# A GRU with a ternary feed-forward layer: the last pass's rows by DMA, and GpSimd's state sum behind DVE's next input

**Profiler page.** The page is one execution under the profiler, slowest core; times in us unless marked ns, Lnnn a source line. Parts: engine busy times, 40 slices in busy tenths (PEclk is TensorE's granted clock), DMA queues, the critical chain, the costliest instruction groups (busy, mean ns, idle before and its releaser), DMA issues.

```text
span 251.0 us, 7979 instructions; the slowest of 8 cores (245.8 to 251.0 us)
## 1 busy us (share of the span) xinstructions
PE 171.6 (68%) x3232; PEld 115.6 (46%) x3232; DVE 169.1 (67%) x476; ACT 148.1 (59%) x397; POOL 104.9 (42%) x222
## 2 busy tenths in 40 slices
PE   0099987695687887776776677685347617976790
PEld 0034334344466665665655566574336414333250
DVE  0004376788668887887878888658656764889941
ACT  2003655477677777876567787446677744768710
POOL 0001123444244435555555555346883811566200
PEclk9999999999999999999999999799997775999798
DMA  5999999200000255310004547100000000000011
GB/s 121 302 336 328 347 332 232 93 4 0 4 3 3 97 201 206 99 81 3 3 9 166 170 170 206 51 3 3 1 3 1 3 0 0 0 0 5 0 42 50
DMA packets 6586, 23.06 MB, mean 92 GB/s; under 512 B 512, under 2 KB 1416, under 8 KB 5392
## 3 DMA queue, kind: packets, MB, share of 16 engines
q1 hardware_dynamic: 6080, 22.15, 27.3%
q10 hardware_dynamic: 464, 0.35, 0.6%
HBM read 21.98 MB, written 0.52 MB: 90 GB/s over the span
## 4 chain that ended last, share of the span: by engine, by line
DVE 28%; POOL 20%; PE 20%; issue 15%; ACT 9%; DMA 4%; POOLq 0%; DVEq 0%; SPq 0%; ACTq 0%
PE banks L628 5%; PE banks L586 5%; DMA stage<-w_ih 4%; DVE change_flat L1071 4%; POOL room_a L425 4%; POOL share_old L415 4%; PE banks L695 4%; DVE change_hi L1075 3%; POOL hcur L432 3%; DVE share_new L1056 3%; POOL base L442 2%; DVE banks L1048 2%; DVE banks L1043 2%; DVE whh_lo L1118 2%; DVE inner L1048 2%
## 5 line engine op out<-in xcount | busy, mean ns | idle before, releaser
L628 PE MATMUL banks<-whh_hi,change_hi 128*32 128x256 f16 x752 | 30.2, 281 | 46.3 <-DVE change_hi L1075 44.8
L628 PEld LDWEIGHTS banks<-whh_hi,change_hi 128*32 128x32 f16 x752 | 16.1, 97 | 58.9 <-DVE change_hi L1075 56.6
L415 POOL TENSOR_TENSOR share_old<-update,hcur 128x128 f32<-128x128 f32 x45 | 20.8, 462 | 52.0 <-ACT update L850 49.7
L586 PE MATMUL banks<-stage 128*32 128x384 f32 x320 | 30.2, 517 | 12.5 <-DMA stage<-w_ih 12.5
L848 ACT ACTIVATE reset<-banks 128x128 f32<-128x128 f32 x47 | 12.9, 276 | 42.5 <-PE banks L628 42.5
L975 ACT ACTIVATE raw<-raw,at 128x512 f32<-128x512 f32 x48 | 31.7, 710 | 0.0
L432 POOL TENSOR_TENSOR hcur<-share_new,share_old 128x128 f32<-128x128 f32 x50 | 24.3, 486 | 15.8 <-DVE share_new L1056 14.8
L968 ACT ACTIVATE scr<-raw 128x512 f32<-128x512 f32 x38 | 23.3, 618 | 0.0
L586 PEld LDWEIGHTS banks<-stage 128*32 128x32 f32 x320 | 11.0, 115 | 26.1 <-issue 25.0
L611 PE MATMUL banks<-gates,identf 128*128 128x256 f32 x60 | 22.5, 459 | 0.0
L1131 DVE TENSOR_SCALAR stage<-raw 128x512 bf16<-128x512 f32 x48 | 21.2, 442 | 0.0
(11 more groups left out here) (163 smaller groups left out, 370.7 us busy)
## 6 DMA issues: line engine op xcount, KB each, us to landing
raw<-w SPq DMA_DIRECT2D x12, 1024.0 KB, 6.5
stage<-w_ih SPq DMA_DIRECT2D x4, 768.0 KB, 13.9
stage<-w_hh SPq DMA_DIRECT2D x3, 768.0 KB, 18.7
gains<-g SPq DMA_DIRECT2D x1, 1024.0 KB, 27.5
stage<-w_hh SPq DMA_DIRECT2D x2, 384.0 KB, 20.4
stage<-x_t SPq DMA_DIRECT2D x1, 640.0 KB, 7.8
gains<-g SPq DMA_DIRECT2D x2, 256.0 KB, 26.4
stage<-x_res SPq DMA_DIRECT2D x1, 512.0 KB, 9.8
```

What stands on the lines that cost most here:

```text
L415: pool.tensor_tensor(share_old[:, :], update, before, ALU.mult).then_inc(old_done, 1)
L586: return pe.matmul(x_home(i)[tile(j), P:], xT[:, k, tile(place(i))], wih[:, k, j, :], start=(k == 0), stop=(k == KC - 1), skip_group_check ...
L628: last = pe.matmul(all_sums(t)[tile(j), HN:UPDATE, :], state[:, tile(k)], w[:, k, j, 0:2 * P], start=False, stop=False, skip_group_check=True)
```

**Old kernel.**

| | before |
|---|---|
| time, median of 3 | 253.24 us (253.18 to 253.61) |
| the profiled execution's own time | 252.9 us |
| span of its slowest core | 251.0 us (cores 245.8 to 251.0) |
| PE busy | 171.6 us (68%) |
| DVE busy | 169.1 us (67%) |
| ACT busy | 148.1 us (59%) |
| POOL busy | 104.9 us (42%) |
| the chain that ended last | DVE 28%, POOL 20%, PE 20%, issue 15%, ACT 9% |

**Reference program.**

```python
def cell(h, x):                       # GRU, 512 steps one after the other
    gi = x @ W_ih + b_ih
    gh = h @ W_hh + b_hh
    i_r, i_z, i_n = jnp.split(gi, 3, axis=-1)
    h_r, h_z, h_n = jnp.split(gh, 3, axis=-1)
    r = jax.nn.sigmoid(i_r + h_r)
    z = jax.nn.sigmoid(i_z + h_z)
    n = jnp.tanh(i_n + r * h_n)
    h_new = (1.0 - z) * n + z * h
    return (h_new, h_new)

def _rmsnorm(x, g):
    return g * (x * jax.lax.rsqrt(jnp.mean(x * x, axis=-1, keepdims=True) + EPS))
def _act_quant(x):
    scale = 127.0 / jnp.clip(jnp.max(jnp.abs(x), axis=-1, keepdims=True), 0.0001, None)
    return jnp.clip(jnp.round(x * scale), -128, 127) / scale
def _ternary_quant(w):
    s = jnp.mean(jnp.abs(w))
    return jnp.round(jnp.tanh(w / (s + EPS))) * jnp.arctanh(s)
def _linear_bit(x, w, g):
    return jnp.einsum('bsd,od->bso', _act_quant(_rmsnorm(x, g)), _ternary_quant(w))

h = gru(cond, x)
y = jax.nn.silu(_linear_bit(h, w1, g1)) * _linear_bit(h, w2, g2)
out = x + _linear_bit(y, w3, g3)
```

**Modification.** There are two parts. First, the full states of a pass stay in `states`, and in the last pass SyncE copies each state's rows by DMA, four DMAs for each span of rows, straight into `htok`; the transpositions, `hist` and ScalarE's copies go. The tokens stay unscaled: ScalarE's square takes the scale 1/H_SCALE, and GpSimd multiplies the inverse root by it, one instruction more per block. Second, for the steps with 3 <= t + 1 < 40 GpSimd's full state waits until DVE has made `change_flat` of step t + 1. The branch for unsettled starts (not taken) is changed alike and not shown.

```diff
-        hcur = sb("hcur", [P, 2, P], F32)
+        states = sb("states", [P, STEPS, P], F32)
...
-        hist = sb("hist", [P, NBLK, KC, P], F32)
...
+        def rows_of(s, j, column, row, n, part):
+            return (htok[j][column:column + n, quarter(part)],
+                    states[part * CHUNKS + row:part * CHUNKS + row + n, s, :])
+
+        ROW_LOADS = [KC * sum(j == block_of for here in SPANS for block_of, _, _, _ in here) for j in range(NBLK)]
...
+            for t in range(LAST, MAIN):
+                sp.wait_ge(h_full, t + 1)
+                for j, column, row, n in SPANS[place(t)]:
+                    for part in range(KC):
+                        sp.dma_start(*rows_of(place(t), j, column, row, n, part)).then_inc(ffn.rows_in[j], 16)
...
-            def whole_state(t):
+            def whole_state(t, behind):
                 pool.wait_ge(new_done, t + 1)
                 pool.wait_ge(old_done, t + 1)
-                pool.tensor_tensor(hcur[:, t % 2, :], share_new[:, t % 2, :], share_old[:, :], ALU.add)\
+                if behind:
+                    pool.wait_ge(flat_done, main_count.inputs(t + 1))
+                pool.tensor_tensor(states[:, place(t), :], share_new[:, t % 2, :], share_old[:, :], ALU.add)\
                     .then_inc(h_full, 1)
...
             # inv_rms
+                if width == 0:
+                    pool.wait_ge(done, 2 * j + 1)
+                    pool.tensor_tensor(st[:, j, dst + 2:dst + 3], st[:, j, dst + 2:dst + 3], INV_H, ALU.mult)\
+                        .then_inc(done, 1)
...
             # token_gains, on GpSimd and on DVE
-                pool.wait_ge(S.tok_sb, j + 1)
+                pool.wait_ge(S.rows_in[j], 16 * ROW_LOADS[j])
...
-                whole_state(t)
+                whole_state(t, BLIND <= t + 1 < LAST)
...
             # PE
-                if t > LAST:
-                    turn_rows(t - 1, main_count)
...
-                if t == TOKENS:
-                    pe.wait_ge(hist_done, FIRST_BLOCK)
-                    transpose_tokens(ffn, 0)
-            turn_rows(MAIN - 1, main_count)
             transpose_rounded(ffn, 0)
             pe.wait_ge(ffn.xqT_sb, 1)
             shift(MAIN, carry_h)
-            pe.wait_ge(hist_done, STEPS)
...
             def rest_of_ffn(S):
-                transpose_tokens(S, 1)
...
             # ScalarE
-            def take_tokens(S, j):
-                act.wait_ge(S.tok_ps, j + 1)
-                act.activation(htok[j], bank[TOK_BANK[j]][:, :], ACT.Identity, scale=INV_H).then_inc(S.tok_sb, 1)
-                act.wait_ge(S.tok_sb, j + 1)
-                act.activation(scr[:, j, :], htok[j], ACT.Square, accum_out=st[:, j, 0:1]).then_inc(S.ss_done, 1)
+            def square_tokens(S, j):
+                act.wait_ge(S.rows_in[j], 16 * ROW_LOADS[j])
+                act.activation(scr[:, j, :], htok[j], ACT.Square, scale=INV_H, accum_out=st[:, j, 0:1])\
+                    .then_inc(S.ss_done, 1)
...
-                if t > LAST:
-                    keep_rows(t - 1, place(t - 1), main_count)
```

More of the change, by code:

```diff
@@ L32, in __init__ @@
     def __init__(self, sem, suffix):
-        (self.tok_ps, self.tok_sb, self.xg_a, self.xg_b, self.ss_done, self.rs_chain, self.rs_done,
+        self.rows_in = [sem(f"rows_in{j}" + suffix) for j in range(2)]
+        (self.xg_a, self.xg_b, self.ss_done, self.rs_chain, self.rs_done,
          self.xmax_done, self.q_chain, self.xs_done, self.xy_done, self.xq_done, self.xqT_ps, self.xqT_sb,
@@ L39, in __init__ @@
             sem(n + suffix) for n in (
-             "tok_ps", "tok_sb", "xg_a", "xg_b", "ss_done", "rs_chain", "rs_done", "xmax_done", "q_chain",
+             "xg_a", "xg_b", "ss_done", "rs_chain", "rs_done", "xmax_done", "q_chain",
              "xs_done", "xy_done", "xq_done", "xqT_ps", "xqT_sb", "a_ps", "b_ps", "silu_done", "hh_done",
@@ L122, in gru_ffn_program @@
         of_gates = psum[:, 0:4 * OW].rearrange("p (b g n) -> p b g n", b=2, g=4)
-        x_bank, rows_bank, cand_bank = bank[4:7], bank[5:7], bank[4]
+        x_bank, cand_bank = bank[4:7], bank[4]
         HN, RESET, UPDATE, XN = range(4)
@@ L149, in gru_ffn_program @@
         carry_head, keep_head, move_head = (turn_rows_by[:, i, :] for i in range(3))
-        left_at = sb("left_at", [P, P], F32)
-        hist = sb("hist", [P, NBLK, KC, P], F32)
         identf = sb("identf", [P, P], F32)
@@ L239, in gru_ffn_program @@
                              "wtanh_done", "wq_done"))
-        STEP_NAMES = ("first_ps", "update_ps", "turned_ps", "reset_done", "update_done", "cand_done", "inner_a", "inner_done",
+        STEP_NAMES = ("first_ps", "update_ps", "reset_done", "update_done", "cand_done", "inner_a", "inner_done",
                       "keep_done", "new_done", "flat_done", "change_done", "change_a", "low_done", "old_done",
-                      "less_done", "h_full", "base_kept", "gates_kept", "hist_done", "shift_ps", "start_done")
+                      "less_done", "h_full", "base_kept", "gates_kept", "shift_ps", "start_done")
         STEP_SEMS = [sem(n) for n in STEP_NAMES]
-        (first_ps, update_ps, turned_ps, reset_done, update_done, cand_done, inner_a, inner_done, keep_done, new_done, flat_done,
-         change_done, change_a, low_done, old_done, less_done, h_full, base_kept, gates_kept, hist_done, shift_ps,
+        (first_ps, update_ps, reset_done, update_done, cand_done, inner_a, inner_done, keep_done, new_done, flat_done,
+         change_done, change_a, low_done, old_done, less_done, h_full, base_kept, gates_kept, shift_ps,
          start_done) = STEP_SEMS
@@ L352, in tanh_pieces @@
             return pieces([t0 + 1 for t0 in MEAN], t)
-        TOK_BANK, XQ_BANK, HIDDEN_BANK, DOWN_BANK = (7, 0), (7, 1), (2, 3), (0, 1)
+        XQ_BANK, HIDDEN_BANK, DOWN_BANK = (7, 1), (2, 3), (0, 1)
         LAST_N = NBLK * NOC - 1
@@ L519, in _ @@
                 else:
-                    share_of_old(t, starts[:, (t + SKIPPED) // STEPS % 2, :] if s == 0 else hcur[:, (t - 1) % 2, :])
+                    share_of_old(t, starts[:, (t + SKIPPED) // STEPS % 2, :] if s == 0 else states[:, s - 1, :])
                 if t + 1 < MAIN and differs(kind(t + 1)):
                     less_base(t, place(t + 1) == 0, place(t + 1), main_count.stored(t + 1 - STEPS))
-                whole_state(t)
+                whole_state(t, BLIND <= t + 1 < LAST)
                 if t == BLIND - 1:
@@ L550, in _ @@
                         for s in range(STEPS):
-                            share_of_old(s, starts[:, 0, :] if s == 0 else hcur[:, (s - 1) % 2, :])
+                            share_of_old(s, starts[:, 0, :] if s == 0 else states[:, s - 1, :])
                             if s + 1 < STEPS:
                                 less_base(s, False, s + 1)
-                            whole_state(s)
+                            whole_state(s, False)
                             if s + 1 < STEPS:
@@ L557, in _ @@
                                 pool.wait_ge(h_full, s + 1)
-                                pool.tensor_copy(base[:, s + 1, :], hcur[:, s % 2, :]).then_inc(base_kept, 1)
-                            if s == HEAD_ROW_PLACE:
-                                pool.tensor_copy(left_at[:, :], hcur[:, s % 2, :])
+                                pool.tensor_copy(base[:, s + 1, :], states[:, s, :]).then_inc(base_kept, 1)
                     pool.drain().then_inc(window_ended, 1)
@@ L630, in first_products @@
                 return last
[L632 to L636, removed]
             def shift(t, by):
@@ L648, in shift @@
                 last.then_inc(shift_ps, 1)
[L650 to L656, removed]
             def transpose_rounded(S, j):
@@ L805, in _ @@
                         pe.matmul(shift_bank[:, 0:P], keep_head, h_head, start=True, stop=False, skip_group_check=True)
-                        pe.matmul(shift_bank[:, 0:P], move_head, left_at[:, :], start=False, stop=True,
+                        pe.matmul(shift_bank[:, 0:P], move_head, states[:, HEAD_ROW_PLACE, :], start=False, stop=True,
                                   skip_group_check=True).then_inc(row_start_ps, 1)
@@ L823, in _ @@
                                 put_gates(s + 1, loop_count)
-                            turn_rows(s, loop_count)
                         shift(STEPS, carry_h if window else carry_head)
@@ L827, in _ @@
                 pe.wait_ge(window_go, 3)
-                transpose_tokens(ffn_again, 0)
                 transpose_rounded(ffn_again, 0)
@@ L907, in rest_of_ffn @@
             def rest_of_ffn(S):
-                take_tokens(S, 1)
+                square_tokens(S, 1)
                 silu(S, 0)
@@ L976, in _ @@
                         .then_inc(wtanh_done, 1)
-                if t > LAST:
-                    keep_rows(t - 1, place(t - 1), main_count)
                 if t == TOKENS:
-                    take_tokens(ffn, 0)
+                    square_tokens(ffn, 0)
                 if t == SCALES:
@@ L985, in _ @@
```

(13 more changed lines are left out.)

**Effect.** Change in run time: -1.4%.

The changed kernel takes 249.28 us (248.45 to 250.36, 4 runs) against 253.21 us for the kernel before in the same comparison: a ratio of 0.986, 95% interval 0.9814 to 0.9905. It is 3.5 us (by the ratio) to 3.9 us (by the medians) faster, where 6.3 us was forecast; by the ratio, 253.24 us becomes 249.7 us, just over the stated range that ended at 249.6.

The account below looks back on a forecast made before the run. The prediction took the recurrence loop of the 45 steps between blind start and feed-forward part as the bound. Its terms, 4.4 + 0.7 + 1.6 - 0.4 = 6.3 us off, gave 246.9 us, range 244.6 to 249.6.

Parts of the forecast that it names:

- The main cause: Recurrence loop: GpSimd's hcur starts about 0.02 us before DVE's change_flat, which then takes 533 ns instead of 292 ns.
- 18 steps of 0.25 us: Steps up to 39 with the slow change_flat: making GpSimd's sum wait takes 4.4 us off the loop.
- GpSimd's idle time: Before GpSimd's next share_old: 1.15 us idle, so the sum ending about 0.4 us later fits.
- the gain would reach the end: Whole kernel: gains on the recurrence loop and at its end add up to 6.3 us off the time.
- some: Part of the 4.4 us possibly given back where the later sum meets DVE's gate copies and roundings; no size given.
- a gain of 0.3 us: Steps 46 and 47: about 0.7 us off for ScalarE's copy, about 0.4 us on for GpSimd's additional multiplication.
- the forecast of 1.6 us: After the last step: DMA rows replace four transpositions (1.12 us) and a copy (0.69 us); 1.6 us won.
- The saved ScalarE copy: Step 46: ScalarE's copy of 0.69 us stands before a late sigmoid; removing it gains about 0.7 us.
- The additional GpSimd multiplication: Step 47: one more GpSimd instruction delays the recurrence by about 0.4 us.
- The landing: After the last sum: a row DMA lands in about 2.1 us, well before the old copy ended.

**Why the prediction had the right direction and too large a gain.**

**The main cause was read rightly.** The kernel is 3.5 to 3.9 us faster mainly because GpSimd's full-state sum no longer starts just before DVE's change_flat. With this order put alone into the kernel before, the time fell by 2.9 us (ratio 0.9886); with the rows by DMA alone it fell by 0.8 us (0.9968). In the kernel before, GpSimd's sum ran from 119.61 to 120.07 us and DVE's change_flat, started 0.02 us later, ended at 120.22 us, after 0.59 us. Where DVE started first, as in this earlier step of the same kernel, DVE took 0.29 us and GpSimd paid instead (core 5, timeline):

```profile
69.04 0.29 DVE L1071 TENSOR_TENSOR change_flat<-share_new,share_old 128x128 f16<-128x128 f32 x1
...
69.09 0.56 POOL L432 TENSOR_TENSOR hcur<-share_new,share_old 128x128 f32<-128x128 f32 x1 [0.56 <-DVE share_new L1056]
```

So the later starter pays. After the change the same form of change_flat takes 293 ns instead of 533 ns, and the steps it feeds shrink by 0.28 us where nothing else fills them. The Trainium skill, "SBUF — State Buffer", section "SBUF: two separate sides", says that a VectorE instruction with two SBUF inputs and a GpSimd instruction that reads SBUF take one port pair as an exclusive lock, and that the first one keeps it for its whole length. The trace agrees in both orders on who pays (DVE 0.59 us as second, 0.29 us as first). It does not show a full wait for the other's end with the whole work behind it: as second, DVE was done 0.15 us after GpSimd, and GpSimd 0.32 us after DVE, each less than the 0.29 and 0.45 us that they take alone. share_new, which has one input in PSUM, keeps 0.29 us beside GpSimd's `old_less`.

**The size of this term was nearly right.** Forecast were 18 steps of 0.25 us, put at 4.4 us (the product is 4.5; with the medians' difference of 0.241 us it is 4.3). The stages from t = 22 to 38 gave 3.5 us (3.7 us on four cores; the other four lost part of it to a pause of TensorE in step 34, of the kind told below). The step to 39 would have given 0.28 us (3.03 us on an undisturbed core, against 3.31 us), and the step to 40 gave 0.29 us on undisturbed cores (3.69 against 3.98 us): about 4.1 us in all. The steps before t = 22 gave nothing, nor did the one to t = 36, which takes 3.5 us in both kernels (3.53 before, 3.47 after in the mean). The sum ended 0.5 us later than before (0.4 was forecast), and that fitted into GpSimd's idle time as forecast.

**The step that failed was that the gain would reach the end.** The forecast allowed for "some" to be given back but put no number on it. Of the 6.3 us the mean span of the cores shows 3.5: up to t = 40 the forecast of 4.4 us became 3.4, between t = 46 and 49 a gain of 0.3 us became a loss of 0.4, behind t = 49 the forecast of 1.6 us became 1.0, and steps 4 to 7, which had no term, lost 0.4 us. In the profiled executions 1.2 us came back in three places:

- Step 38 took 4.38 us in the mean instead of 3.97, though it should have shrunk to 3.03. TensorE pauses in the middle of its matmuls just after the DMA engines were full with loads (on core 0 full until 155.6 us, the pause from 155.96 to 157.26 us). What it waits for is its next instructions: in the traces of all six kernels the pause ends 1.2 to 1.7 us after a 16 KB packet of kind "instruction" has ended, and it is missing where that packet started 0.97 us or more before the step. With the 512 KB load of the residual rows issued in step 43 and no longer in front of this packet, the pause fell from 7 cores to 2, the step to 3.24 us, and the kernel's ratio from 0.986 to 0.9816 (the intervals of the two ratios overlap).
- Between t = 46 and 49, 0.4 us came on, where the forecast had 0.3 us off. The saved ScalarE copy was real: at full clock the stage from t = 47 to 48 fell from 3.79 to 3.32 us (0.7 us was forecast). The additional GpSimd multiplication cost 0.35 us as forecast (4.39 to 4.74 us), so at full clock the two nearly cancel. And in the last pass TensorE's granted clock drops to half for two or three steps, and this stretch now lies later. The stage from t = 46 to 47 takes 3.27 us at 2.4 GHz and 3.89 us at 1.2 GHz, and six cores are in the slow case instead of two. The windows of that stage on core 0, before and after (us; busy time of TensorE, its weight loads, VectorE, ScalarE and GpSimd; granted clock, DMA share, GB/s):

```profile
184.70:187.90 3.20, 2.24 (x41) 1.84 (x41) 2.48 (x8) 2.13 (x8) 1.31 (x4) 0.98 0.01 3
```

```profile
186.70:190.60 3.90, 3.05 (x36) 2.16 (x36) 2.66 (x9) 1.79 (x6) 1.39 (x4) 0.50 0.03 7
```

  Earlier in this pass (t = 43 to 46) half clock costs little, because GpSimd's chain of small instructions already makes most of these steps 4.17 us long at either clock. On five cores of the kernel before the stretch lay there. On every core where step 38 had been stretched to 4.7 us or more it came late, in both kernels, and with the residual load moved it was early again on six of eight. One core of the changed kernel has no pause in step 38 and the late stretch all the same. What the clock does and where the pause lies go together on most cores; that one sets the other is not shown.
- In steps 4 to 7 the later sum meets DVE's weight splitting: a split takes 800 ns instead of 732 (medians), and two steps are 0.1 us longer. With the new wait left out of these steps both numbers go back. The other 0.2 us of the 0.4 us in this stage is the spread of the step from t = 5 to 6, which takes about 3.3 us or about 4.5 us in every kernel, on three cores long before and on four after: those whose granted clock is 0.50 there for 3.4 us.

**The end was mis-sized: 1.6 us forecast, 1.0 us measured.** The landing was taken as 2.1 us from the row of a single 256 KB transfer. The last of the row DMAs took about that, 1.9 us from the start of its issue to the use of its rows. But the last step needs four of them, each keeps SyncE about 0.7 us (562 to 1362 ns over all 44 on core 0), and the rows arrived 4.1 us after the sum. The second block's gains therefore start 11.1 instead of 12.4 us after the last change_flat. The additional GpSimd multiplication, which the forecast counted in step 47 alone, stands in the second block's chain as well and takes 0.3 us of this back, so that the first use of the gate products comes 15.2 instead of 16.2 us after the last change_flat.

That the whole stretch behind t = 49 is also 1.0 us shorter is partly chance. The last instruction of the output's first block began 39.2 to 39.5 us after the last change_flat, against 39.8 to 40.5 us on five cores before, and 41.2 to 41.3 us on the other three, whose stretch at half clock (granted clock 0.50) in the down projection lasts some 6.8 us instead of 3.4. With the order alone, which changes nothing there, the stretch behind t = 49 already fell from 50.4 to 49.9 us, as none of its cores had the long one. The rows are worth 0.5 us on top of the order and 1.1 us on top of the kernel before.

The Trainium skill, "DMA: Bandwidth & Descriptors", section "Anatomy of one DMA — SWDGE (gpsimd) path", gives about 2.0 us of fixed cost for a DMA issued from GpSimd, most of it completion. These are issued from SyncE, and here the issuing of four in a row (2.9 us) was longer than the 1.3 us from its end to the first use.

**What to carry to other kernels.**

When a DVE instruction with two SBUF inputs on a loop's path takes nearly twice as long in one form as in another, look at what GpSimd starts just before it; if GpSimd's instruction has slack, let it wait for DVE's. A gain in the middle of a loop is not yet a gain at the end: follow it stage by stage on all cores, since a wait for instructions behind a burst of loads, or a half-clock stretch, may then fall on a step that cannot hide it; a load that is not needed soon is better issued behind the burst. Price a copy replaced by DMAs by the number of DMAs in its last step (here 0.7 us of issue each), not by bytes.

**What the runs showed of the hardware that was not expected.**

- TensorE can pause for up to 1.78 us (2.13 us with the new wait left out of 16 steps) in the middle of a group of matmuls that wait for no semaphore. The pause ends 1.2 to 1.7 us after a 16 KB packet of kind "instruction" has ended on a DMA queue of its own, and this packet comes later behind a burst of loads: with 512 KB taken out of the burst the pause was seen on two cores instead of seven.
- A small DMA from SBUF to SBUF (40 of 12 to 13 KB, 4 of 1 KB) occupies SyncE for 562 to 1362 ns, median 714 ns on core 0; four in a row take 2.9 us.
- Starting a GpSimd sum that is off the path 0.4 us later made instructions of another engine 9% slower (DVE's weight splits of 732 ns became 800 ns), and that added 0.1 us to each of two steps of the path.
